# Where a weight product on GpSimd, a layer norm and several small preparations stand in the order of a fused image block

## The edit

`fuse(1)` on GpSimd now waits for image 1's attention sums (`mean_dve`), the end of `reorder(1)` on VectorE. Image 0's `norm1` and `norm1_end` move ahead of the first and the second product of image 1's probabilities. On TensorE `attend(1, 1)` moves behind `hidden(0)` and the first tap of `dense(0, 0)`. `batch_norms` and two thirds of `halves` go to later places of VectorE's stream, and so do the preparation of `mix` and, on TensorE and ScalarE, the small products and copies for `mix` and `wvo`. Six instead of four taps of image 1's `depthwise` precede `signs`.

```diff
-NORM2_CUTS, SHIFT_CUT = (4, 7), 5
+NORM2_CUTS, LATE_CUTS, SHIFT_CUT = (4, 7), (6, 8), 5
...
             fuse(0)
-            pool.wait_ge(prob_dve, 2 * B)
+            pool.wait_ge(mean_dve, B)
             fuse(1)
...
-            act.wait_ge(wvo_pe, 1)
-            act.copy(wvo[:, :], PB[:, 7, 0:C]).then_inc(wvo_act, 1)
-            act.activation(o_bias, PB[:, 7, C:C + 1], ACT.Identity, bias=col("bo")).then_inc(wvo_act, 1)
...
             first_relu(1)
+            act.wait_ge(wvo_pe, 1)
+            act.copy(wvo[:, :], PB[:, 7, 0:C]).then_inc(wvo_act, 1)
+            act.activation(o_bias, PB[:, 7, C:C + 1], ACT.Identity, bias=col("bo")).then_inc(wvo_act, 1)
...
             head_reciprocal(1)
+            norm1(0)
             probabilities(1, range(0, 1))
-            norm1(0)
+            norm1_end(0)
             probabilities(1, range(1, 2))
-            norm1_end(0)
             reorder(1)
             depthwise(0, range(0, DEPTH_CUTS[0]))
             norm1(1)
             depthwise(0, range(*DEPTH_CUTS))
             norm1_end(1)
             depthwise(0, range(DEPTH_CUTS[1], TAPS))
-            depthwise(1, range(0, NORM2_CUTS[0]))
+            depthwise(1, range(0, LATE_CUTS[0]))
             signs()
-            batch_norms()
             halves()
             norm2(0)
-            depthwise(1, range(*NORM2_CUTS))
+            depthwise(1, range(*LATE_CUTS))
             norm2_end(0)
-            depthwise(1, range(NORM2_CUTS[1], TAPS))
-
-            dve.wait_ge(narrow_in, 16)
...
+            depthwise(1, range(LATE_CUTS[1], TAPS))
+
+            def mixer():
...
             first_units(0)
+            batch_norms()
             first_sums(0)
...
             first_units(1)
+            halves_second()
             first_sums(1)
+            mixer()
             edges(1)
+            halves_third()
...
             spread(0, 0, rec1_dve, rep1_pe)
             attend(1, 0)
-            attend(1, 1)
...
             hidden(0)
-            keep_warm(0, 1)
+            dense(0, 0, range(0, 1))
+            attend(1, 1)
+            dense(0, 0, range(1, 3))
             project(1)
-            dense(0, 0, range(0, DENSE_CUTS[0]))
+            dense(0, 0, range(3, DENSE_CUTS[0]))
             variance(1, 0, lsq_act, var_pe)
...
-            pe.wait_ge(rec2_dve, 1)
-            mm(PB[0:C2, 1, PX:PX + C4], bn(bn_scale, 4, 0, C4).to_broadcast([C4, C2]), ident[0:C4, 0:C4], start=True, stop=True, tile_position=(0, 0))
-            mm(PB[C2:C2 + P1, 1, PX:PX + C4], bn(bn_bias, 4, 0, C4).to_broadcast([C4, P1]), ident[0:C4, 0:C4], start=True, stop=True, tile_position=(0, C2),
-               skip_group_check=True).then_inc(fold_pe, 1)
             spread(0, 1, rec2_dve, rep2_pe)
-            pe.wait_ge(late_in, 16)
-            pe.wait_ge(hid_act, SPARSE[2])
-            mm(PB[:, 7, 0:C], l3[:, 2 * C:3 * C], l3[:, 3 * C:4 * C], start=True, stop=True)
-            mm(PB[:, 7, C:C + 1], l3[:, 3 * C:4 * C], col("bv"), start=True, stop=True).then_inc(wvo_pe, 1)
...
             spread(1, 1, rec2_dve, rep2_pe)
-            keep_warm(0, 3)
+            mm(PB[0:C2, 3, 0:C4], bn(bn_scale, 4, 0, C4).to_broadcast([C4, C2]), ident[0:C4, 0:C4], start=True, stop=True, tile_position=(0, 0))
+            mm(PB[C2:C2 + P1, 3, 0:C4], bn(bn_bias, 4, 0, C4).to_broadcast([C4, P1]), ident[0:C4, 0:C4], start=True, stop=True, tile_position=(0, C2),
+               skip_group_check=True).then_inc(fold_pe, 1)
+            keep_warm(0, 2)
...
             fold_first(1)
+            pe.wait_ge(late_in, 16)
+            mm(PB[:, 7, 0:C], l3[:, 2 * C:3 * C], l3[:, 3 * C:4 * C], start=True, stop=True)
+            mm(PB[:, 7, C:C + 1], l3[:, 3 * C:4 * C], col("bv"), start=True, stop=True).then_inc(wvo_pe, 1)
             pe.wait_ge(t2_act, 1)
             second_sums(0)
```

More of the change, by code:

```diff
@@ L704, in halves, with halves_second, halves_third @@
                 dve.wait_ge(adder_in, 16)
-                for minus, w in ((n1a, w1a), (n2a, w2a), (n3a, w3a)):
-                    own.mark(dve.tensor_scalar(minus[:, :], w, -0.5, None, ALU.mult))
+                own.mark(dve.tensor_scalar(n1a[:, :], w1a, -0.5, None, ALU.mult))
+                own.link(dve.tensor_tensor(half_w1[:, :].rearrange("p (g s) -> p g s", g=GR), half8.rearrange("p (g s) -> p g s", g=GR),
+                                           w1a.unsqueeze(1).to_broadcast([C, GR, OS]), ALU.mult))
+                dve.sem_inc(halves_dve, 1)
+            def halves_second():
+                own.mark(dve.tensor_scalar(n2a[:, :], w2a, -0.5, None, ALU.mult))
                 own.link(dve.tensor_reduce(w2_sum[:, :], w2a.rearrange("p (t s) -> p s t", t=TAPS), AX.X, ALU.add))
[L708 to L711, removed]
+                dve.tensor_tensor(half_w2[:, :].rearrange("p (g s) -> p g s", g=GR), half8.rearrange("p (g s) -> p g s", g=GR),
+                                  w2_sum[:, :].unsqueeze(1).to_broadcast([C, GR, OS]), ALU.mult).then_inc(halves_dve, 1)
+            def halves_third():
+                own.mark(dve.tensor_scalar(n3a[:, :], w3a, -0.5, None, ALU.mult))
                 own.link(dve.tensor_reduce(shift3_sum[:, :], raw2[0:P1, P1 + KX * P1:RAWW], AX.X, ALU.add))
                 own.link(dve.tensor_scalar(half_t3[:, :], half32[0:P1], shift3_sum[:, :], None, ALU.mult))
-                dve.sem_inc(halves_dve, 1)
+                dve.tensor_tensor(half_w3[:, :], half32, w3a, ALU.mult).then_inc(halves_dve, 1)
             def maximum(b, p):
@@ L813, in _ @@
             depthwise(0, range(DEPTH_CUTS[1], TAPS))
-            depthwise(1, range(0, NORM2_CUTS[0]))
+            depthwise(1, range(0, LATE_CUTS[0]))
             signs()
-            batch_norms()
             halves()
             norm2(0)
-            depthwise(1, range(*NORM2_CUTS))
+            depthwise(1, range(*LATE_CUTS))
             norm2_end(0)
-            depthwise(1, range(NORM2_CUTS[1], TAPS))
-            dve.wait_ge(narrow_in, 16)
[L824 to L829, removed]
+            depthwise(1, range(LATE_CUTS[1], TAPS))
+            def mixer():
+                dve.wait_ge(narrow_in, 16)
+                dve.memset(py1[C2:C2 + 1], 1.0).then_inc(mix_dve, 1)
+                dve.memset(mix[C2:C2 + 1, 0:C2], 0.0).then_inc(mix_dve, 1)
+                dve.tensor_copy(mix[0:C2, 0:C2], p1).then_inc(mix_dve, 1)
+                dve.wait_ge(fold_pe, 1)
+                dve.tensor_tensor(mix[0:C2, C2:C2 + C4], q2[:, 0:C4], PB[0:C2, 3, 0:C4], ALU.mult).then_inc(mix_dve, 1)
+                dve.tensor_copy(mix[C2:C2 + 1, C2:C2 + C4], PB[C2:C2 + 1, 3, 0:C4]).then_inc(mix_dve, 1)
             def distance(src, w, i):
@@ L1200, in _ @@
             pe.wait_ge(b2_act, 1)
-            pe.wait_ge(wvo_act, 2)
             second(1, SECOND)
@@ L1214, in _ @@
                 add(4, g, zeros[:, 0:P1], zeros[:, :])
+            pe.wait_ge(halves_dve, 2)
             add(4, 3, half_w2[:, :], ones)
             fold_first(1)
+            pe.wait_ge(late_in, 16)
+            mm(PB[:, 7, 0:C], l3[:, 2 * C:3 * C], l3[:, 3 * C:4 * C], start=True, stop=True)
+            mm(PB[:, 7, C:C + 1], l3[:, 3 * C:4 * C], col("bv"), start=True, stop=True).then_inc(wvo_pe, 1)
             pe.wait_ge(t2_act, 1)
@@ L1219, in _ @@
             shift_second(1)
+            pe.wait_ge(halves_dve, 3)
+            pe.wait_ge(mix_dve, 5)
             mm(PB[:, 3], half_w3[:, :], ones, start=True, stop=False, skip_group_check=True)
@@ L1248, in _ @@
                 ins.then_inc(turn_pe, 1)
-            pe.wait_ge(mix_dve, 5)
             for b in range(B):
```

## The program it belongs to

```python
x = _L0_conv_ref(x, ...)   # windowed attention, then a convolutional feed-forward
x = _L1_conv_ref(x, ...)   # three rounds of "shift" convolution and "adder" convolution
x = _L2_conv_ref(x, ...)   # channel attention
x = _L3_conv_ref(x, ...)   # attention over the pixels

# _L0_conv_ref
attn = jax.nn.softmax(attn, axis=1)
o = jnp.einsum('bhij,bhjd->bhid', attn, v).transpose(0, 2, 1, 3).reshape(Bw, N, C)
o = o @ out_w.T
...
x = rs1[None, :, None, None] * x_temp + _ln_nchw(o, gamma1, beta1)
h = jnp.einsum('bchw,oc->bohw', x, pw1_w)
h = h + _dwconv(h, dw_w)
h = sr_scale * jnp.square(jax.nn.relu(h)) + sr_bias
y = jnp.einsum('bchw,oc->bohw', h, pw2_w)
return rs2[None, :, None, None] * x + _ln_nchw(y, gamma2, beta2)

# _L1_conv_ref
out = adder_conv(shift_conv(x, w1s), w1a)          # adder: -sum |p - w|
out = jax.nn.relu(bn(out, g1, b1, m1, v1))
out = adder_conv(shift_conv(out, w2s, stride=1, pad=1), w2a, pad=1)
out = jax.nn.relu(bn(out, g2, b2, m2, v2))
out = adder_conv(shift_conv(out, w3s), w3a)
out = bn(out, g3, b3, m3, v3)
return jax.nn.relu(out + x)
```

## Baseline

| | before |
|---|---|
| time, median of 3 runs | 175.95 us (175.01 to 176.41) |
| the profiled execution's own time | 175.32 us |
| its span on the slowest core | 173.3 us |
| TensorE busy | 157.9 us, 91% |
| VectorE busy | 122.3 us, 71% |
| ScalarE busy | 99.3 us, 57% |
| GpSimd busy | 19.5 us, 11% |
| the chain that ended last, by engine | PE 70%, DVE 15%, ACT 5%, DMA 4% |

### Profiler output for the unedited kernel

One profiled execution on the slowest core, in us unless ns is written; L12 is line 12 of the kernel. 1 busy time (PEld: TensorE's weight loads), 2 busy tenths in 40 slices (PEclk: granted clock), 3 DMA queues, 4 the chain that ended last, 5 costly groups with the idle time before them and its releaser, 6 DMA issues.

```text
span 173.3 us, 3294 instructions; the slowest of 8 cores (170.1 to 173.3 us)
## 1 busy us (share of the span) xinstructions
PE 157.9 (91%) x1306; PEld 101.9 (59%) x1306; DVE 122.3 (71%) x306; ACT 99.3 (57%) x210; POOL 19.5 (11%) x41
## 2 busy tenths in 40 slices
PE   6796989899489999999999998899999988999983
PEld 2474757455469788865555543355554536768942
DVE  0974359998959997965279996599999972300482
ACT  2854357946013324344269995799999956320350
POOL 3639000320500020000000000000000001500000
PEclk9999699999969999999999999999999999999999
DMA  5514388400000000000000000000000000000001
GB/s 142 110 18 57 100 215 247 171 0 6 4 0 0 0 0 0 4 0 0 4 2 0 0 4 0 0 0 4 2 0 4 0 0 2 0 4 0 0 0 61
DMA packets 2851, 5.01 MB, mean 29 GB/s; under 512 B 1426, under 2 KB 2132, under 8 KB 2708
## 3 DMA queue, kind: packets, MB, share of 16 engines
q1 hardware_dynamic: 2064, 4.24, 8.7%
q10 hardware_dynamic: 772, 0.56, 1.5%
HBM read 4.48 MB, written 0.32 MB: 28 GB/s over the span
## 4 chain that ended last, share of the span: by engine, by line
PE 70%; DVE 15%; ACT 5%; DMA 4%; issue 3%; ACTq 1%; DVEq 0%
PE PB L1131 18%; PE PB L1122 14%; PE PB L1098 7%; PE PB L1240 5%; PE PB L994 4%; DVE conv L773 3%; PE PB L943 3%; DMA bias_rows<-postab 2%; DMA early_pack<-in_early 2%; PE PB L1110 2%; DVE prob L743 2%; DVE x2p L763 2%; PE PB L1092 2%; PE PB L1163 2%; PE PB L1282 1%
## 5 line engine op out<-in xcount | busy, mean ns | idle before, releaser
L836 DVE TENSOR_SCALAR prob<-t,adder_pack 128x512 f32<-128x512 f32 (+1 forms) x86 | 33.0, 470 | 0.1
L1131 PE MATMUL PB<-products,adder_pack 128*32 128x512 f32 x104 | 30.6, 604 | 0.4 <-ACT products L551 0.4
L1131 PE MATMUL PB<-prob,adder_pack 128*32 128x512 f32 x152 | 30.6, 597 | 0.0
L551 ACT ACTIVATE products<-PB,n3a 128x512 f32<-128x512 f32 x52 | 30.2, 896 | 0.5 <-DVE t L876 0.5
L1122 PE MATMUL PB<-prob,adder_pack 128*32 128x512 f32 (+1 forms) x110 | 20.7, 561 | 0.0
L1122 PE MATMUL PB<-products,adder_pack 128*32 128x512 f32 (+1 forms) x66 | 19.2, 554 | 0.0
L551 ACT ACTIVATE products<-t2p,n2a 128x512 f32<-128x512 f32 x27 | 16.8, 714 | 2.7 <-DVE t2p L867 2.7
L836 DVE TENSOR_SCALAR prob<-t2p,adder_pack 128x512 f32<-128x512 f32 x45 | 17.9, 490 | 0.1
L1098 PE MATMUL PB<-x2p,ffw 128*128 128x256 f32 x72 | 17.1, 382 | 0.0
L1131 PEld LDWEIGHTS PB<-prob,adder_pack 128*32 128x32 f32 x152 | 13.1, 108 | 5.7 <-DVE prob L836 1.4
L932 PE MATMUL PB<-zeros 128*128 128x512 bf16 x47 | 13.6, 421 | 1.3 <-POOL zeros L357 1.3
(11 more groups left out here) (262 smaller groups left out, 262.9 us busy)
## 6 DMA issues: line engine op xcount, KB each, us to landing
ffw<-in_dw SPq DMA_DIRECT2D x1, 1152.0 KB, 11.8
late_pack<-in_late SPq DMA_DIRECT2D x1, 864.0 KB, 14.4
ffn_pack<-in_ffn SPq DMA_DIRECT2D x1, 594.0 KB, 5.4
adder_pack<-in_adder SPq DMA_DIRECT2D x1, 407.5 KB, 12.6
attn_pack<-in_attn SPq DMA_DIRECT2D x1, 386.0 KB, 7.1
bias_rows<-in_mask ACTq DMA_DIRECT2D x1, 320.0 KB, 6.5
x_raw<-in_x SPq DMA_DIRECT2D x2, 128.0 KB, 3.5
out<-result SPq DMA_DIRECT2D x2, 128.0 KB, 1.7
```

Source lines behind the costliest of these rows:

```text
L551: act.activation(slot[:, 0:PX] if len(src.shape) == 2 else slot, src, ACT.Abs, bias=bias, scale=0.5).then_inc(unit_act, 1)
L836: dve.tensor_scalar(slot[:, 0:PX] if len(src.shape) == 2 and src.shape[-1] == PX else slot, src, w, None, ALU.max).then_inc(unit_dve, 1)
L1131: ins = mm(PB[P1 * j:P1 * j + P1, 3], sel32[:, P1 - 1 - u % P1:2 * P1 - 1 - u % P1], slot, start=False, stop=False, tile_position=(0, P1 * ...
```

## Timing with the edit

Change in run time: +1.8%.

| | before | after |
|---|---|---|
| undisturbed executions | 175.01 to 176.41 us | 178.17 and 178.53 us |
| ratio, with its 95% interval | 1 | 1.0176 [1.0100, 1.0252] |
| the profiled execution's own time | 175.32 us | 178.17 us |
| its span on the slowest core | 173.3 us | 176.3 us |
| TensorE busy | 157.9 us | 162.1 us |

The change made the kernel slower by about 1.8%. The ratio rests on two executions of after; the plain medians, 178.35 us of these two and 175.85 us of four of before, give 1.014, inside the interval.

The account below looks back on a forecast made before the run. From 48 to 77 us the prediction saw a chain of waits over TensorE, fed by norms and depthwise steps on VectorE; its terms summed to 1.1 us more, taken as 0.7, giving 176.6 us, range 173.1 to 178.1.

Parts of the forecast that it names:

- The block on VectorE: Near 48.5 us, ahead of image 1's norm: depthwise steps wait for second fusing until about 51.0, norm 0.3 us later.
- The clock: Behind TensorE's idling of about 4 us ahead of image 1's norm: some 2 us of products take 1.4 us longer.
- The small products: On TensorE at 68 to 70 us: products leaving save 0.6 us; 0.3 returns later, shorter first-layer waits save 0.3.
- The sum: Over the whole kernel: 0.3 + 1.4 - 0.6 + 0.3 - 0.3, or 1.1 us more, taken as 0.7.
- The strongest other way: Depthwise unblocked or ahead of fusing: image 1's norm 2 us earlier, about 173.3 us; chance of over 1% faster 0.29.

Follow-up runs that it names:

- later half of the change alone: Kernel after with the fusing's wait and the norm order of before put back, leaving moved preparations, small products and six taps ahead of signs: ratio 0.9934.

## Looking back

### Why the prediction was wrong, and where it was right

The main cause of the slowdown is the new wait of GpSimd's second fusing (its product of weights, `fuse(1)`) together with the new order. The fusing now starts just as image 1's attention sums are done, which is also when VectorE's depthwise steps are ready; the first of them takes 2.91 us and ends 0.28 us behind the fusing (the first pair took 3.31 instead of 0.88 us). Image 1's norm stands behind ten such steps and comes later, TensorE idles 3.48 us in front of it, and its clock falls to half around the end of that pause. With this wait alone put back, and all else of the change kept, the kernel took 0.9861 times the time of before; with it, 1.0176. The same wait in the order of before cost little, 1.0042: there the fusing starts 4.4 us behind the reciprocal of image 1's head sums, a step ahead of all that the change moves, instead of 5.5 us, and lets VectorE go earlier.

The stretches below count from that reciprocal. `x2p` is the tile that the norm ends in and the feed-forward reads; hidden(1) is the first use of image 1's.

- **The block on VectorE: right, but measured against a core with a dip of its own.** The prediction said that depthwise would be ready just when the fusing begins, and would wait for its end, so that image 1's norm came 0.3 us later than before. The fusing does hold the first step for its whole 2.62 us. Against the core that the prediction read, the slowest of before, image 1's x2p came under 0.1 us later (14.41 against 14.34 us); against the seven others, 0.85 us later (13.56 us). On that one core the clock had dropped behind TensorE's pause of 1.95 us, so that the products ahead of depthwise took 1.87 instead of 1.14 us; the prediction took this dip for what the kernel always does. The Trainium skill, page "SBUF — State Buffer", section "Who interferes with whom", says that a VectorE instruction with two SBUF inputs contends with a GpSimd instruction that reads SBUF, because its second input comes through a read interface that the two share; the traces agree, with image 0's add at 2.61 us beside the fusing and 0.43 us away from it.
- **The clock: right in kind, and the term that was mis-sized most.** The prediction said that about 2 us of products behind the pause would take 1.4 us longer, and then took 0.7 instead of 1.1 us for the whole sum because the clock need not fall for the whole stretch. That is the step that failed. It counted nothing for the products that follow these 2 us, and even its own row, 0.53 of the clock, would make 2 us of products 1.8 us longer. The clock fell on every core; it stood at half for some 3.5 us on five of them and for some 6.9 us on three, the slowest among them. With the pause filled by 14 products of zeros and nothing else altered, the clock stayed full there and the stretch from the reciprocal to the last result took 127.93 us on the median core, against 129.24 us there and 130.10 us on the slowest core with the change. So the fall cost 1.3 us on the median core and 2.2 us on the slowest: there 1.2 us ahead of hidden(1) (15.68 against 14.46 us) and 1.0 us from hidden(1) on. The time is that of the slowest core, so the larger figure counts.
- **The small products: right in sign, about half the size.** The prediction took 0.6 us off at 68 to 70 us, gave 0.3 us back later and counted 0.3 us for shorter waits, 0.6 us gained in all. The later half of the change alone gained 0.34 us between hidden(1) and the end on the median core. The four pieces that left the chain were 0.74 us (the prediction left out one of 0.12 us), but the products for wvo take 0.54 us of it at their new place near 87 us.
- **The sum.** On the slowest core 0.85 and 2.2 less 0.34 us make 2.7 us, which is what its stretch grew by over the usual 127.41 us (to 130.10). In the prediction's sum the same terms are 0.3, 1.4 less 0.4, and -0.6, or 0.7 us: it had the sign and a quarter of the size.
- **What chance added.** The two executions behind the ratio, 178.17 and 178.53 us, lie 0.07 and 0.43 us above the range. Of the 3.0 us between the two profiled spans, the stretch of the slowest core accounts for 1.85 us (128.25 to 130.10, as before's slowest core carried its own dip) and 1.1 us lies ahead of the reciprocal (44.0 against 42.9 us), where the change does nothing yet. After's next slowest core needed 175.1 instead of 176.3 us; by that, an estimate, the time without the late start would have been 177.0 us and inside the range. So that the range was missed is in part bad luck; that the clock's term was too small is not.
- **The other side.** The strongest other way, depthwise not blocked and the kernel near 173.3 us, did not happen; but the kernel with the fusing's wait put back, in which the block nearly vanishes, took 172.15 to 173.91 us, so that price was right. In it the new order of norm and attention is worth 1.3 us up to hidden(1).

### What to carry to other kernels

A GpSimd instruction that shares SBUF reads with VectorE needs a stretch as long as itself in which VectorE runs no instruction with two SBUF inputs, and the same change that moves its release can close that stretch: look for it in the new order (here while image 1's attention is multiplied out, copied and summed), not in the old one. A lateness of 0.85 us on the engine that feeds TensorE came with 1.3 to 2.2 us more as the clock fell around the pause, so count the pause as well as the delay. Compare stretches from a common event on all cores, since a single slowest core can carry its own dip: here a forecast took such a dip for the rule.

### What the runs showed of the hardware that was not expected

The clock's fall came with pauses of rather different length, as the traces count TensorE's idle time: with 3.48 us and with 2.27 us on every core, with 1.95 us on one core of eight before and, at the same place, on two of eight with the later half alone, and with 1.32 us on none. Why the same pause of 1.95 us brought it on some cores and not on others isn't shown. With 1.32 us of pause, in the kernel with the fusing's wait put back, the same six taps took 1.46 us on all cores; with the longer pauses they took 2.41 to 2.77 us (3.48 us) and 2.28 to 2.77 us (2.27 us).

The VectorE instruction that meets the fusing, image 0's add or the first depthwise step, ended 0.28 to 0.29 us behind the fusing's end on all eight cores of all six kernels, wherever the fusing stood. The fusing itself took 2.62 to 2.64 us each time. With the change the depthwise step's recorded start is even 0.01 us ahead of the fusing's, on all eight cores, and still it is the step that waits; so the order of the recorded starts does not tell which of two such instructions will be held. A copy from PSUM and a sum that reads one SBUF tensor took their usual 0.29 and 0.42 us wholly inside the fusing, in the kernel with its wait put back.
